# A recommendation kernel (gathers, pair products, two MLPs): half tiles, remainders from PSUM, a new stage order

## The chip, the cores and the metric

The kernel runs on one core of one Trainium2 chip. The metric is the device time of one execution, in microseconds, lower is better. The input has 512 samples, so the core works on four tiles of 128 samples. All data are float32.

## The reference

For each of 512 samples: 13 dense values pass a bottom MLP (512, 256, 128, relu after each layer). 26 tables of 12500 rows of 128 values are looked up, one row each. The dense result and the 26 rows are 27 vectors of 128; their 351 pairwise dot products, with the dense result ahead of them (479 values), pass a top MLP.

```python
dense_out = _mlp(dense, [bw0, bw1, bw2], [bb0, bb1, bb2])
sparse_embeds = emb_tables[jnp.arange(NUM_SPARSE)[None, :], sparse]
features = jnp.concatenate([dense_out[:, None, :], sparse_embeds], axis=1)
inter = jnp.einsum('bnd,bmd->bnm', features, features)
interacted = inter[:, _TRIU[0], _TRIU[1]]
concat = jnp.concatenate([dense_out, interacted], axis=-1)
out = _mlp(concat, [tw0, tw1, tw2, tw3, tw4], [tb0, tb1, tb2, tb3, tb4])   # 1024, 1024, 512, 256, 1
```

`_mlp` is `relu(x @ W + b)`, layer after layer. The indices drawn can lie above 12499 and are clamped.

## The kernel before, in words

Each wide product of the top MLP is done in three products of float32r operands: high part by high weights, high part by the weights' remainder, and remainder of the activations by high weights (L423). A "high part" is the value rounded by a cast (ScalarE makes whi, L651; VectorE makes hhi, Xhi), and a remainder is the value minus its high part, by VectorE (wlo L565, hlo L626, Xlo L592).

**Stages.** `stages()` (L89) writes out one list, ORDER, by hand; each of TensorE, VectorE and ScalarE walks that same list and does its own part of a stage. Stages are: BT, B0, B1, B2 (bottom MLP, TensorE and a relu on ScalarE); W p (split of weight piece p of 17, each 128 x 1024); F k j (transposes of up to four gathered tables of tile k to a PSUM bank psT, and the copy into FT, VectorE for even j and ScalarE for odd); D k (dense result into FT); G k c (pair products of 32 of the 128 samples, four samples to a product, "grams", with the copies out; tile 0 does them in two passes, GL for the first 14 tables and GH for the others); X k (split of the pair products); M k layer n part (products into one of two PSUM banks psO, with ScalarE's copy to z, L685, at the end of each group); A k layer half (transposes of z, four relus with bias on ScalarE, L636, split on VectorE, L624 and L626); M3 k (last wide layer; VectorE adds the bias and takes the dot product with tw4, L601 and L603).

**Gathers.** POOL issues 104 indirect DMAs (L346), one per tile and table: 128 rows of 512 bytes into one of 18 buffers. The one that reuses a buffer waits for the transposes of the gather that held it (L345).

**Copies of pair products.** `take_pairs` (L495): a gram chunk fills two banks of psG, and there are two such pairs. VectorE and ScalarE each copy two of the four samples of each product: two copies to `low` (L509, 14 rows and columns), ten to X (L518). SyncE then moves five groups of rows of `low` into X by DMA once a tile (`move_low`, L294), and VectorE splits X after that.

**Weights.** SyncE loads the 17 pieces of 512 KB through five buffers `raw`; piece p waits for the remainder of piece p - 5 (L313). SyncE also holds back the last pieces behind a gather and behind the first `move_low`.

## Time and profile before

| | us |
|---|---|
| median of three runs | 212.18 |
| lowest, highest | 211.04, 214.29 |
| span of the profiled execution | 211.2 |

No time of its own is shown for the profiled execution apart from its span; the span runs from the first to the last instruction of the core. Of it, TensorE's products are busy 178.0 us, VectorE 110.8, ScalarE 102.9, POOL 108.8. In the rows below, PE is TensorE, PEld its weight loads, DVE is VectorE, ACT ScalarE, POOL GpSimd and SP SyncE. A row of a timeline gives start and duration in us, engine, line, operation, output and inputs with their shapes, the number of instructions merged, and in brackets the idle time before it with what ended it. The records of consecutive products overlap, so the distance of their starts, not their length, is what one costs.

### The profile page before, as it was taken

The page shows a single profiled execution, that of the slowest core. Times are in us where ns is not written, and L with a number is a line of the kernel's source. Part 1 is how long each engine was busy: PE and PEld are TensorE (multiplying, and loading weights), DVE is VectorE, ACT ScalarE, POOL GpSimd, SP SyncE. Part 2 cuts the span into 40 slices and gives each one's busy share as a digit, 9 for nine tenths or more (in the row PEclk, how much of TensorE's full clock was granted, in tenths as well). Part 3 has the DMA queues.
Part 4 walks back from the last instruction along what each step waited for, and adds up shares of the span by engine and source line. Part 5 has one row for each costly group of instructions (what it writes and reads, how often), then busy time and mean ns, then how long its engine had stood idle before and what let it go on. Part 6 is the DMA issues. An engine that isn't in the chain of part 4 may idle for free.

```text
span 211.2 us, 3084 instructions
## 1 busy us (share of the span) xinstructions
PE 178.0 (84%) x988; PEld 144.9 (69%) x988; DVE 110.8 (52%) x358; ACT 102.9 (49%) x335; POOL 108.8 (52%) x111
## 2 busy tenths in 40 slices
PE   1886879329949999796999999599999949999973
PEld 1433359119927888785888897489889937888962
DVE  4437079314798814883671188655226882260333
ACT  2835266213994615993343099445226961431430
POOL 3788787778778777777777777157100000000000
PEclk9996799856988999999999999999999996999999
DMA  4998755389463322434333333214100000000000
GB/s 115 354 368 245 250 140 142 50 204 295 64 199 52 47 41 50 59 49 65 50 54 54 54 54 54 40 23 55 25 0 0 6 11 1 0 0 3 0 0 0
DMA packets 8605, 17.26 MB, mean 82 GB/s; under 512 B 2759, under 2 KB 4199, under 8 KB 8590
## 3 DMA queue, kind: packets, MB, share of 16 engines
q0 software_dynamic: 3328, 6.82, 20.3%
q1 hardware_dynamic: 4974, 10.21, 14.3%
q8 instruction: 8, 0.13, 0.2%
...
## 4 chain that ended last, share of the span: by engine, by line
PE 47%; ACT 14%; DVE 5%; issue 2%; SPq 1%; DMA 1%; DVEq 0%; ACTq 0%
PE psO L425 36%; ACT X L518 7%; ACT low L509 3%; PE psT L372 3%; PE psT L436 3%; PE psT L483 3%; PE psG L395 2%; ACT z L636 2%; SPq L301 1%; DVE X L518 1%; DVE hlo L626 1%; ACT z L685 1%; DMA X<-low 1%; DVE hhi L624 1%; DVE low L509 1%
## 5 line engine op out<-in xcount | busy, mean ns | idle before, releaser
L346 POOL DMA_INDIRECT emb<-in_tables,rows x104 | 107.9, 1038 | 39.1 <-issue 29.6
L425 PE MATMUL psO<-whi,hhi 128*128 128x512 f32 (+1 forms) x104 | 41.5, 399 | 5.7 <-DVE hlo L626 5.6
L395 PEld LDWEIGHTS psG<-FT 128*123 128x123 f32 x320 | 37.6, 195 | 3.9 <-DVE X L518 1.8
L395 PE MATMUL psG<-FT 128*123 128x104 f32 x320 | 38.2, 278 | 2.4 <-ACT X L518 1.1
L425 PE MATMUL psO<-whi,hlo 128*128 128x512 f32 (+1 forms) x104 | 39.8, 382 | 0.0
L425 PE MATMUL psO<-wlo,hhi 128*128 128x512 f32 (+1 forms) x104 | 39.6, 381 | 0.0
L636 ACT ACTIVATE z<-psT,vec 128x128 f32<-128x128 f32 x80 | 23.0, 369 | 17.9 <-PE psT L436 17.8
L565 DVE TENSOR_TENSOR wlo<-raw,whi 128x1024 fp32r<-128x1024 f32 x17 | 20.2, 1224 | 19.3 <-ACT whi L651 19.3
L685 ACT COPY z<-psO 128x512 f32<-128x512 f32 (+1 forms) x21 | 11.9, 568 | 36.6 <-PE psO L425 34.2
L518 ACT COPY X<-psG 16x16 f32<-16x16 f32 (+4 forms) x160 | 26.2, 185 | 5.0 <-PE psG L395 3.3
L518 DVE COPY X<-psG 16x16 f32<-16x16 f32 (+4 forms) x160 | 26.4, 181 | 4.0 <-PE psG L395 2.1
L372 PE MATMUL psT<-ident,emb 128*128 128x128 f32 x104 | 18.1, 285 | 10.6 <-DMA emb<-in_tables,rows 10.6
L425 PEld LDWEIGHTS psO<-whi,hhi 128*128 128x128 f32 x104 | 19.9, 191 | 9.7 <-DVE hlo L626 6.8
L372 PEld LDWEIGHTS psT<-ident,emb 128*128 128x128 f32 x104 | 13.1, 143 | 16.6 <-DMA emb<-in_tables,rows 7.8
L624 DVE CAST hhi<-z 128x256 fp32r<-128x256 f32 x32 | 9.4, 294 | 25.7 <-ACT z L636 25.3
L425 PEld LDWEIGHTS psO<-whi,hlo 128*128 128x128 f32 x104 | 20.0, 192 | 3.7
L425 PEld LDWEIGHTS psO<-wlo,hhi 128*128 128x128 f32 x104 | 19.9, 192 | 3.0
L492 DVE COPY FT<-psT 128x512 f32<-128x512 f32 (+1 forms) x16 | 11.1, 691 | 19.9 <-PE psT L372 19.7
L492 ACT COPY FT<-psT 128x512 f32<-128x512 f32 (+2 forms) x16 | 9.1, 568 | 19.1 <-PE psT L372 19.1
L651 ACT CAST whi<-raw 128x1024 fp32r<-128x1024 f32 x17 | 17.1, 1051 | 0.0
L509 ACT COPY low<-psG 14x112 f32<-14x112 f32 x32 | 11.4, 355 | 9.0 <-PE psG L395 8.6
L509 DVE COPY low<-psG 14x112 f32<-14x112 f32 x32 | 11.1, 346 | 7.8 <-PE psG L395 7.2
...
## 6 DMA issues: line engine op xcount, KB each, us to landing
...
emb<-in_tables,rows POOLq DMA_INDIRECT x104, 3.4
...
```

The costliest lines, as they stand in the source:

```text
L346: nc.gpsimd.indirect_dma_start(out=emb[:, n % RING, :], out_offset=None, in_=tables, in_offset=bass.IndirectOffsetOnAxis(ap=rows[:, n:n + ...
L372: last = nc.tensor.transpose(ps[:, P * a:P * a + P], emb[:, n % RING, :], ident[:, :])
L395: last = nc.tensor.matmul(psG[m % 2][0:GROWS, g // 4, GCOLS * (g % 4):GCOLS * (g % 4) + GCOLS], FT[:, b:b + 4, :].rearrange("p b f -> p (b ...
L425: last = nc.tensor.matmul(psO[j % 2][:, 0:width], a, b, start=(t == 0 and i == 0), stop=(t == kt - 1 and i == 2))
L492: return copy(FT[:, :, 1 + fs[0]:1 + fs[0] + len(fs)], psT[n % 2][:, 0:P * len(fs)].rearrange("p (f b) -> p b f", f=len(fs))).then_inc(t_p ...
L509: last = copy(at(low, b), pairs(b)[32 * b:32 * b + NLOW, 0:NLOW])
L518: last = copy(at(X[32 * q:32 * q + r, t0:t1], b), pairs(b)[32 * b:32 * b + r, j + t0:j + t1])
L565: nc.vector.tensor_tensor(wlo[layer][:, t, :], raw[:, s[1] % RAW, :], whi[layer][:, t, :].bitcast(F32), ALU.subtract).then_inc(w_lo_made, 1)
L624: nc.vector.tensor_copy(hi[:, a:a + 2], h[:, a:a + 2]).then_inc(h_hi_made, 1)
L636: return nc.scalar.activation(dst, src, ACT.Relu, bias=vec[0:dst.shape[0], col:col + 1])
L651: nc.scalar.copy(whi[layer][:, t, :], raw[:, s[1] % RAW, :]).then_inc(w_hi_made, 1)
L685: nc.scalar.copy(dst, psO[O_JOB[s[:4]] % 2][:, 0:width]).then_inc(z_put, 1)
```

## The change

A half tile is 64 samples (SUB). A gather now takes two tables for 64 samples (partitions 0 to 63 and 64 to 127): still 104 of them, 13 for a half tile, through 20 buffers. FT and `low` hold 64 samples. A half tile's grams are two chunks of eight products (G s 0, G s 1), which together fill psG, now one buffer of four banks. EL s copies the low part and EX s the high part, each for both chunks in one (two and ten copies per engine); only half tile 1 uses the two passes GL and GH. `move_low` runs eight times, X s splits 64 columns of the three sets in two instructions.

Weights: no ring, each piece has its place in `raw`; pieces 0 to 11 are issued at once, then the wide row (1.5 MB: all biases of the top MLP and tw4, broadcast), `move_low(0)`, and the last five pieces after the bottom MLP. For pieces 0 to 11 TensorE multiplies the rounded weights with the identity into PSUM, and VectorE subtracts from there: pieces 0 to 7 in two pairs of banks of psG, 8 to 11 in the two banks of psO.

Top MLP: Z moves psO to z with the bias added, on VectorE. A: ScalarE's relu goes from psT straight into hhi, one instruction of 512 columns. L: VectorE makes hlo from psT by max and subtraction.

The order of stages is written anew, and feature copies of half tiles from 2 on are ScalarE's except the last (13th gather).

```diff
-RING = 18
-RAW = 5
+SUB = P // 2
+F_FROM = [0, 4, 8, 12, 13]
+RING = 20
+VIA_PSUM = 12
+VIA_G = 8
...
     order = [("BT",), ("B0", 0), ("B0", 1), ("B0", 2), ("B0", 3), ("W", 0), ("W", 1), ("B1", 0), ("W", 2),
-             ("W", 3), ("W", 4), ("F", 0, 0), ("F", 0, 1), ("B1", 1), ("W", 5), ("F", 0, 2), ("B2",), ("D", 0),
...
+             ("F", 0, 0), ("W", 3), ("B1", 1), ("W", 4), ("F", 0, 1), ("B2",), ("W", 5), ("D0", 0), ("W", 6),
+             ("F", 0, 2), ("W", 7), ("F", 0, 3), ("DS",), ("G", 0, 0), ("G", 0, 1), ("EL", 0), ("EX", 0), ("D0", 1),
+             ("W", 8), ("F", 1, 0), ("W", 9), ("X", 0), ("W", 10), ("F", 1, 1), ("W", 11), ("GL", 1, 0), ("GL", 1, 1),
+             ("EL", 1), ("M", 0, 0, 0, 0, 1), ("F", 1, 2), ("M", 0, 0, 1, 0, 1), ("F", 1, 3), ("GH", 1, 0),
+             ("GH", 1, 1), ("EX", 1), ("X", 1)]
...
+        first = [m(0, 0, 1, 4), z(0, 0), f[0], m(0, 1, 1, 2), a(0, 0), m(0, 1, 2, 4), lo(0, 0), z(0, 1), f[1], d]
+        order += first + w[0:1]
+        order += [m(1, 0, 0, 1), a(0, 1), m(1, 0, 1, 4), lo(0, 1), w[1], f[2], m(1, 0, 4, 8), z(1, 0), f[3], w[2]]
         if k == 0:
+            order += [m(1, 1, 0, 2), a(1, 0), lo(1, 0), g[0], g[1], g[2], g[3], w[3], w[4], d2, m(1, 1, 2, 4), f2[0],
+                      m(1, 1, 4, 8), z(1, 1), g[4], f2[1], m(2, 0, 0, 1), a(1, 1), lo(1, 1), m(2, 0, 1, 4),
+                      m(2, 0, 4, 6), f2[2], f2[3], g2[0], g2[1], g2[2], g2[3], m(2, 0, 6, 8), z(2, 0), g2[4]]
         elif k + 1 < TILES:
+            order += [g[0], g[1], m(1, 1, 0, 1), a(1, 0), lo(1, 0), g[2], m(1, 1, 1, 4), f2[0], g[3], d2,
+                      m(1, 1, 4, 8), z(1, 1), f2[1], f2[2], m(2, 0, 0, 1), a(1, 1), lo(1, 1), g[4], m(2, 0, 1, 2),
+                      f2[3], g2[0], g2[1], g2[2], m(2, 0, 2, 4), m(2, 0, 4, 8), g2[3], z(2, 0), g2[4]]
...
+        if k + 1 < TILES:
+            order += [("M", k + 1, 0, 0, 0, 1), a(2, 0), lo(2, 0), ("M", k + 1, 0, 1, 0, 1), ("M3", k), ("Y", k)]
...
+def by_act(s):
+    return s[2] != 3 if s[1] >= 2 else s[2] % 2 == 1
...
 SyncE
+            for p in range(VIA_PSUM):
+                load_piece(p)
+            sp.dma_start(wide[:, :], wide_row.partition_broadcast(P)).then_inc(wide_loaded, 16)
+            move_low(0)
+            sp.wait_ge(bottom_product, 8)
+            sp.wait_ge(bottom_out, 8)
+            sp.wait_ge(idx_step, 3)
+            for p in range(VIA_PSUM, PIECES):
+                load_piece(p)
+            for s in range(1, SUBS):
+                move_low(s)
...
 TensorE, grams of half tile s
+                    if s == 0:
+                        pe.wait_ge(w_lo_made, VIA_G)
+                    elif kind == "GH":
+                        pe.wait_ge(low_taken_dve, s + 1)
+                        pe.wait_ge(low_taken_act, s + 1)
+                    else:
+                        pe.wait_ge(g_taken_dve, s)
+                        pe.wait_ge(g_taken_act, s)
...
 TensorE, weight pieces
+                elif s[0] == "W" and s[1] < VIA_PSUM:
+                    pe.wait_ge(ident_r_made, 1)
+                    pe.wait_ge(w_hi_made, p + 1)
+                    if p < 2:
+                        pe.wait_ge(bottom_out, 5)
+                    else:
+                        pe.wait_ge(w_lo_made, p - 1 if p < VIA_G else p)
...
+                    for n in range(2):
+                        last = nc.tensor.matmul(ps[:, n, :], ident_r[:, :], whi[layer][:, t, BANK * n:BANK * n + BANK],
+                                                start=True, stop=True)
+                    last.then_inc(w_hi_in_psum, 1)
...
 VectorE
+                    if p < VIA_PSUM:
+                        dve.wait_ge(w_hi_in_psum, p + 1)
+                        hi = w_bank(p).rearrange("p n c -> p (n c)")
...
+                    nc.vector.tensor_tensor(wlo[layer][:, t, :], raw[layer][:, t, :], hi,
+                                            ALU.subtract).then_inc(w_lo_made, 1)
...
+                elif s[0] == "X":
+                    dve.wait_ge(low_moved, 16 * LOW_MOVES * (n + 1))
...
+                elif s[0] == "Z":
+                    nc.vector.tensor_tensor(z_of(k, layer, n), psO[:, O_JOB["M", k, layer, n] % 2, 0:at.stop - at.start],
+                                            wide[:, bias + at.start:bias + at.stop], ALU.add).then_inc(z_put, 1)
+                elif s[0] == "L":
+                    dve.wait_ge(h_hi_made, L_JOB[s] + 1)
+                    nc.vector.scalar_tensor_tensor(
+                        out=hlo[layer][:, at, :].rearrange("p a b -> p (a b)"),
+                        in0=psT[bank][:, 0:P * (at.stop - at.start)], scalar=0.0,
+                        in1=hhi[layer][:, at, :].bitcast(F32).rearrange("p a b -> p (a b)"),
+                        op0=ALU.max, op1=ALU.subtract).then_inc(h_split, 1)
...
 ScalarE
-                    nc.scalar.copy(dst, psO[O_JOB[s[:4]] % 2][:, 0:width]).then_inc(z_put, 1)
...
+                    nc.scalar.activation(hhi[layer][:, at, :].rearrange("p a b -> p (a b)"),
+                                         psT[bank][:, 0:P * (at.stop - at.start)], ACT.Relu).then_inc(h_hi_made, 1)
```

For the last tile the new order after `first` and the line behind it is m(1, 1, 0, 1), a(1, 0), lo(1, 0), m(1, 1, 1, 8), z(1, 1), m(2, 0, 0, 1), a(1, 1), lo(1, 1), m(2, 0, 1, 4), m(2, 1, 0, 4), m(2, 0, 4, 8), z(2, 0), m(2, 1, 4, 6), a(2, 0), lo(2, 0), m(2, 1, 6, 8), z(2, 1), a(2, 1), lo(2, 1), M3, Y. In an m, the numbers are layer, column half, first and last block of 128 inputs; f, g and d are those of half tile 2k + 2, f2, g2 and d2 those of 2k + 3, and g stands for G 0, G 1, EL, EX, X.

## Rows read from the trace of the kernel before

**Rows 1.** The page: busy time, share of span and instructions of each engine
```profile
PE 178.0 (84%) x988; PEld 144.9 (69%) x988; DVE 110.8 (52%) x358; ACT 102.9 (49%) x335; POOL 108.8 (52%) x111
```

**Rows 2.** Windows: bounds, length, busy PE, PEld, DVE, ACT, POOL, clock, DMA share, GB/s
```profile
10.00:20.00 10.00, 7.51 (x16) 3.37 (x16) 6.17 (x6) 5.33 (x7) 8.17 (x7) 0.86 0.93 322
18.60:24.80 6.20, 6.20 (x9) 2.58 (x10) 1.70 (x2) 0.72 (x1) 4.98 (x5) 0.56 0.87 273
47.00:61.50 14.50, 11.40 (x78) 10.48 (x77) 9.62 (x45) 10.72 (x45) 11.35 (x11) 0.85 0.71 206
61.50:100.25 38.75, 35.55 (x199) 29.82 (x200) 24.97 (x81) 22.97 (x81) 29.74 (x30) 0.96 0.35 53
134.50:173.10 38.60, 35.82 (x218) 31.04 (x218) 21.39 (x83) 20.08 (x77) 7.57 (x8) 1.00 0.11 17
```

**Rows 3.** Timeline of TensorE's products, 0 to 61 us
```profile
7.91 6.59 PE L456 MATMUL psO<-g,b 128*128 128x512 f32 x8
...
18.77 6.20 PE L456 MATMUL psO<-g,b 128*128 128x512 f32 x8
...
46.41 0.45 PE L372 MATMUL psT<-ident,emb 128*128 128x128 f32 x1 [3.83 <-DMA emb<-in_tables,rows]
...
47.96 5.19 PE L395 MATMUL psG<-FT 128*123 128x104 f32 x32
```

**Rows 4.** Timeline of ScalarE, 0 to 30 us
```profile
6.80 2.42 ACT L636 ACTIVATE g<-psG,vec 128x512 f32<-128x512 f32 x4 [0.95 <-PE psG L450]
9.10 2.01 ACT L651 CAST whi<-raw 128x1024 fp32r<-128x1024 f32 x2
...
28.17 0.69 ACT L636 ACTIVATE D<-psG,vec 128x512 f32<-128x512 f32 x1 [1.54 <-PE psG L463]
```

**Rows 5.** Timeline of POOL: two gathers
```profile
9.19 0.95 POOL L346 DMA_INDIRECT emb<-in_tables,rows  x1 [0.30 <-issue]
10.44 1.79 POOL L346 DMA_INDIRECT emb<-in_tables,rows  x1 [0.31 <-issue]
```

**Rows 6.** Groups by line and shape: count, busy us, mean ns, idle before
```profile
L636 ACT ACTIVATE z<-psT,vec 128x128 f32<-128x128 f32 x80 | 23.0, 369 | 17.9 <-PE psT L436 17.8
L565 DVE TENSOR_TENSOR wlo<-raw,whi 128x1024 fp32r<-128x1024 f32 x17 | 20.2, 1224 | 19.3 <-ACT whi L651 19.3
...
L509 DVE COPY low<-psG 14x112 f32<-14x112 f32 x32 | 11.1, 346 | 7.8 <-PE psG L395 7.2
...
L492 DVE COPY FT<-psT 128x512 f32<-128x512 f32 x12 | 8.6, 718 | 10.9 <-PE psT L372 10.6
...
L518 DVE COPY X<-psG 24x24 f32<-24x24 f32 x32 | 6.2, 193 | 0.4
...
L636 ACT ACTIVATE g<-psG,vec 128x512 f32<-128x512 f32 x4 | 2.4, 688 | 0.9 <-PE psG L450 0.9
...
L601 DVE TENSOR_TENSOR psT<-psT,wide 128x256 f32<-128x256 f32 x4 | 1.7, 433 | 2.7 <-PE psT L483 2.7
```

**Rows 7.** The chain that ended last, in order of time: start, us, what
```profile
61.52 4.61 PE psO L425 x12
...
111.48 2.75 PE psO L425 x12
...
134.52 3.71 PE psO L425 x15
...
173.13 5.29 PE psO L425 x15
```

**Rows 8.** Timeline of VectorE: last low copies of tile 1, and Xhi
```profile
94.06 0.70 DVE L509 COPY low<-psG 14x112 f32<-14x112 f32 x2
...
99.64 0.23 DVE L590 CAST Xhi<-X 128x128 fp32r<-128x128 f32 x1 [3.09 <-DMA X<-low]
```

**Rows 9.** Timeline of SyncE: the store of the result
```profile
209.21 0.37 SPq L329 DMA_DIRECT2D out<-y  x1
```

More of the change, by code:

```diff
@@ L153, in f_put, with columns, kt_of @@
+G_JOB = {s: n for n, s in enumerate(s for s in ORDER if s[0] in ("G", "GL", "GH"))}
+assert [s[1:] for s in Z_JOB] == [s[1:] for s in O_JOB] == [s[1:] for s in A_JOB] == [s[1:] for s in L_JOB]
+def columns(k, layer, n):
+    width = BANK // 2 if (k, layer) == (TILES - 1, 2) else BANK
+    return slice(width * n, width * (n + 1))
+def kt_of(layer):
+    return 4 if layer == 0 else 8
+def by_act(s):
+    return s[2] != 3 if s[1] >= 2 else s[2] % 2 == 1
 def f_put(s):
@@ L373, in features, with gram @@
                 last.then_inc(full, 1)
[L375 to L377 removed]
+            def gram(stage):
+                kind, s, c = stage
                 if c == 0:
[L380 to L381 removed]
+                    jobs = range(F_LOW if kind == "GL" else FJOBS)
+                    for bank, count in sorted(dict(f_put(("F", s, j)) for j in jobs).items()):
@@ L398, in gram @@
                 last.then_inc(g_full, 1)
             def product(s):
-                _, k, layer, n, part = s
+                _, k, layer, n, t0, t1 = s
                 j = O_JOB[s[:4]]
-                if j >= 2 and part == 0:
+                if j < 2 and t0 == 0:
+                    pe.wait_ge(w_lo_made, VIA_PSUM)
+                elif t0 == 0:
                     pe.wait_ge(z_put, j - 1)
-                kt = CUTS[layer][-1]
-                for t in range(CUTS[layer][part], CUTS[layer][part + 1]):
+                at = columns(k, layer, n)
@@ L407, in product @@
+                ps = psO[:, j % 2, 0:at.stop - at.start]
+                for t in range(t0, t1):
                     if layer == 0:
@@ L430, in turn @@
+                    if last_t:
+                        last.then_inc(o_full[j % 2], 1)
             def turn(s):
-                _, k, layer, half = s
-                pe.wait_ge(z_put, O_JOB["M", k, layer, half] + 1)
+                _, k, layer, n = s
+                pe.wait_ge(z_put, Z_JOB["Z", k, layer, n] + 1)
                 ps, full = t_bank(s)
-                src = z2 if layer == 2 else z
-                for a, at in enumerate(range(columns(s).start, columns(s).stop, P)):
-                    last = nc.tensor.transpose(ps[:, P * a:P * a + P], src[:, at:at + P], ident[:, :])
+                src = z_of(k, layer, n)
@@ L437, in turn @@
+                for i in range(src.shape[1] // P):
+                    last = nc.tensor.transpose(ps[:, P * i:P * i + P], src[:, P * i:P * i + P], ident[:, :])
                 last.then_inc(full, 1)
@@ L692, in _ @@
-                    col = (C_TB0, C_TB1, C_TB2)[layer] + columns(s).start // P
-                    for a, at in enumerate(range(columns(s).start, columns(s).stop, P)):
-                        last = relu(dst[:, at:at + P], psT[n % 2][:, P * a:P * a + P], col + a)
-                        if a % 2:
-                            last.then_inc(h_put, 1)
+                    nc.scalar.activation(hhi[layer][:, at, :].rearrange("p a b -> p (a b)"),
+                                         psT[bank][:, 0:P * (at.stop - at.start)], ACT.Relu).then_inc(h_hi_made, 1)
```

488 lines of the change are left out of this document (229 added, 259 removed), and 4 rows, old and new, of the table order.

## The prediction

> **What bounds the kernel now.** First the page's busy times and its chain: TensorE is busy 84% of the span [rows 1] and leads the chain that ended last. Then the windows by stage, to see what the average hides. From 61.5 us on, each tile keeps TensorE busy for 35.8 us of 38.6 [rows 2]: that is the bound, with one stall of about 2.8 us per tile. Ahead of 61.5 it is something else: TensorE works 11.4 of the last 14.5 us there, at a granted clock of 0.85 [rows 2]. So the third look is TensorE's timeline before 61.5: the two B1 groups take 6.6 and 6.2 us (the second at a granted clock of 0.56 [rows 2], mostly 1.2 GHz), the last transposed gather of tile 0 is waited for until 46.4, then come the high grams, their copies and the X split, and the first full product starts at 61.52 [rows 3]. ScalarE's timeline of that stretch shows that its relus of B0 end at 9.2, the first two weight casts at 11.1, and that of D at 28.86 [rows 4]. POOL's shows gathers of 0.95 us, and of 1.79 at 10.44, where VectorE subtracts two SBUF operands for the first weight pieces [rows 5].
>
> **The change, part by part. New operations, priced.** Grams' copies: with half tiles, one copy takes what two chunks gave, so counts halve and elements double. A copy of 24 elements costs 193 ns and one of 112 costs 346 [rows 6]: 1.74 ns an element. A low copy (224) is then 0.54 us, the high ones (48, 32, 16) 0.235, 0.21 and 0.18. For one half tile an engine does two low (1.1 us) and ten high (2.2 us): 3.3, so 6.6 per tile, against 8 low of 0.346 and 40 high of up to 0.193 before: 10. Move out of PSUM with the bias: 433 ns for 256 columns and 1224 for 1024 [rows 6] give 0.70 for 512. ScalarE's relu straight into hhi is the 688 ns of the 512-wide ACTIVATE, in place of four of 369 that overlap [rows 6]; the VectorE remainder is 0.70 as well. The trace has no weight remainder out of PSUM: from below it is bounded by ScalarE's cast of the same width, 1.0 (2.01 for two [rows 4]), from above by four times the 433 ns of the 256-wide add with PSUM on both sides, 1.73; I take 1.22, what it costs out of SBUF, since that is the same operation and width. Its 24 identity products of 512 columns are new on TensorE: 0.23 us each at the high clock (2.75 for twelve), 0.38 where the clock starts low (4.61 for twelve) [rows 7]. Per piece, with the weight load and the drain, I take 0.8 to 1.0 from cast to readable PSUM (bounds: 0.5 for two bare products, 1.3 for two with a weight load and a drain of 0.25 each at the low clock).
>
> **The start, walked in program order.** This is where I choose: the edit is cheap by its busy time (24 products, 5.5 to 9 us on an engine that idles here), but TensorE takes its stages in order, and ScalarE and VectorE follow the same list, so each piece is a relay of cast, product, subtraction.
> (a) B1(0) started at 7.91 [rows 3]. Now the products of pieces 0 and 1 stand ahead of it, and the second cast ends at 11.1 [rows 4]: B1(0) starts at 11.7, 3.8 late, and ends at 18.3.
> (b) ScalarE takes relu 0.7, then casts pieces 2 and 3 (1.05 each); TensorE must do both products and four transposes before B1(1), which starts near 21.8. It takes 6.2 us at the low clock (the group at 18.77) or half at the high one; its end b is 25.0 to 28.2. I take 27.
> (c) Relu 0.9 with the wait, cast of piece 4 1.05, its product and F(0,1) 1.2, B2 1.9, relu 0.7: D is ready at b + 5.8 = 32.8 (28.86 before).
> (d) The first gram, which now borrows its PSUM banks from the pieces, waits for eight remainders. After D: cast 1.05, product 0.75, then VectorE's remainders of 5, 6 and 7 (3.7), D0 (0.2) and F(0,2) (0.72 [rows 6]): gram at b + 12.2 = 39.2. Then 32 passes 3.5 (5.19 where they began at the low clock [rows 3]), low 1.1, high 2.2: 46.0.
> (e) Pieces 8 to 11 share one pair of banks, so nothing overlaps: cast 1.05, product 1.0, remainder 1.22, product 1.0, remainder 1.22, product 1.0, F(1,1) with its copy 1.0, cast 1.05, product 1.0: 9.6. The low grams of half tile 1 3.5, two first products with F(1,2), F(1,3) and their copies 2.8, high grams 3.5, their copies 2.2, X 0.65: in all 22.2. The first full product starts at 68.2, against 61.52 [rows 7]: **+6.7 us**.
> Gathers don't bind this: twelve subtractions no longer hold POOL, gather 25 is issued near 36 and lands near 40, and it is asked for near 60. The twelve pieces (6.3 MB) are now issued without waits on remainders; at the 322 GB/s of [rows 2] they have landed by 25, well ahead of the casts of pieces 5 to 11. POOL's ring of 20 then stops it for some 5 us until F(1,2); it regains this, since 26 gathers of 1.25 take 32.5 us of a tile of 40.
> SBUF — State Buffer of the Trainium skill (Who interferes with whom) says that a VectorE instruction with two SBUF inputs contends with a GpSimd one that reads SBUF; by it alone the edit would bring every early gather forward, and by that rule the first rival below would be the outcome.
>
> **The loop.** TensorE's work per tile stays: 96 products, 46 transposes, 64 gram passes, the last layer: 35.8 us [rows 2]. The question is its stalls. In a middle tile I find three. First, the grams wait for the copy of the 13th gather, which stands on VectorE behind the move out of z(1,0): 0.2 + 0.7 + 0.35 after the product, 1.2 us. Second, the grams of the second half tile wait for its last feature copy, behind L(1,1) and X(s): in time from the tile's start, TensorE is through at 25.7, A(1,1) ends at 25.85, L 26.6, X 27.2, copy 27.6: 1.8 us. Third, L(2,0) stands behind X(t), which waits for five low moves: from the last low copy's end (94.77) to Xhi (99.64) it was 4.85 us [rows 8]. Grams end 31.0, low copies 32.2, rows moved 37.0, X 37.7, L 38.4, TensorE through at 37.2: 1.2 us. Together 4.2: tile = 40.0 us, in place of 38.6. In tile 0 the remaining five pieces ride on ScalarE and VectorE too: z(1,1) stands behind two remainders and the high copies (2.2), the second grams' feature copy (0.9), z(2,0) behind the high copies with only 1.4 us of product to cover them (1.9), the last layer (2.2), one smaller (0.3): 7.5, and the clock starts low once more (12 products in 4.6 us where 2.75 is normal [rows 7]: 1.9). Tile 0 = 45.2.
> The last tile has no gathers or grams: 24.4 us of work with its first products done ahead, some 1.5 of stalls around z and L, and a tail from the last product of 2.8 to y and 2.0 for storing (from 209.21 to the span's end [rows 9]): 30.7.
> Sum: 68.2 + 45.2 + 2 x 40.0 + 30.7 = 224.1, against the profiled span of 211.2; the median shown stands 1.0 above this span. I give **224**.
>
> **Rivals.** A, the other side: **the start is bound by gathers**, as the wait until 46.4 suggests [rows 3], and their freeing decides. Then the first full product comes when gather 25 (landed 40) has gone through high grams, copies and X, 6.3 us: 46 to 47, and the total is 46.5 + 45.2 + 80 + 30.7 = 202. It decides if the relay of pieces ends before the gather lands at 40, that is if it costs under 0.8 us a piece from piece 2 on. Against it: three engines need over 1.0 each by rows, and B1 stands twice between. Chance 0.1.
> B: **the loop's stalls close**. The copies fall by a third, and ScalarE loses some 7 us per tile. If feature copies and L arrive in time, three tiles run at 35.8 and the total is 68.2 + 37.7 + 71.6 + 29.5 = 207; with half of the stalls, 214. For it: each stall rests on a wait of 1 to 2 us, within the error of durations that no row shows. Against it: VectorE has taken over the moves out of PSUM, and three of its instructions wait in line. Chance 0.25, of it 0.1 faster and 0.15 within 2%.
> C: **the clock stays low**. Where TensorE idled 2.8 us ahead of 173.13, fifteen products took 5.29 us, against 3.71 at 134.52 [rows 7]. If its sparse work between b and 68 runs low (grams 5.19 for 32 passes, as at 47.96 [rows 3]) and one stall per tile does the same, it is +4 at the start and 3 x 1.6: 233. Chance 0.13.
> TensorE: Matmul & The Clock Gate of the Trainium skill (Part 4) says that transposes don't count as busy for the clock as products do; by it the relay's gaps weigh more, and C's 233 would be the sum.
> The forecast has 0.52, its own range 216 to 230.
>
> **How the numbers follow.** Within 2% is about what a measurement can tell from no change. Faster by more: 0.1 of A and 0.1 of B, 0.2. Same: 0.15 of B and 0.03 of the forecast's low edge, 0.18. Slower: 0.62. The range for 8 in 10 reaches down to B's 207 and up to 230: it leaves out A, a little of B and half of C.
>
> **What would show it.** Right: B1(0) near 11.7, D near 32, first gram near 39, first full product near 68, gather 25 landed 20 us before its transposition, gathers at 0.95 beside the remainders, tile period near 40 with waits of TensorE on VectorE's FT copy and L. Wrong: the first full product before 60, or tile periods under 37.5. TensorE's busy time should be some 5 to 8 us above 178.

## The result, and the profile after

| | before | after |
|---|---|---|
| median, us | 212.17 (4 runs) | 240.60 (238.57 to 242.02, 4 runs) |
| profiled span, us | 211.2 | 240.1 |

The ratio is 1.1315, with a 95% interval of 1.1252 to 1.1379: the changed kernel is 13% slower. The forecast was 224.0 with a range up to 230, so the sign was right and the size was not: 28.4 us lost where 12 were expected. Ratios here and below leave disturbed, slower runs out, medians do not, and the traces of e3, e6, e9 and e12 are of such runs; where they differ, the ratio decides.

The page of the changed kernel: the busy line that answers to [rows 1], and the granted clock in 40 slices of 6 us.

```profile
PE 192.0 (80%) x980; PEld 154.1 (64%) x980; DVE 92.0 (38%) x215; ACT 72.3 (30%) x165; POOL 101.4 (42%) x112
...
PEclk9999997755557599999968999998999999999999
```

VectorE and ScalarE work less than before (92 and 72 in place of 111 and 103), as the change's bigger copies promise. TensorE is busy 14 us longer with about the same number of products. Its clock row says why: digits 5 to 7 from 36 to 84 us, and a dip at 120 us. The prediction had named 5 to 8 us for the 14.

The windows of the changed kernel, columns as in [rows 2]: the B1(1) stretch, the first grams, the pieces' relay, the second half tile's grams, then tiles 0, 1 and 2, each from its first product with Xhi to the next tile's (which starts 0.1 to 0.2 us before the bound of the row).

```profile
21.50:28.00 6.50, 5.08 (x16) 2.61 (x16) 2.95 (x3) 2.23 (x4) 4.97 (x6) 1.00 1.05 406
38.60:47.10 8.50, 5.29 (x32) 5.11 (x32) 4.01 (x14) 3.04 (x13) 4.72 (x5) 0.75 0.26 50
47.10:58.20 11.10, 6.30 (x17) 4.11 (x18) 5.06 (x8) 4.50 (x5) 5.66 (x6) 0.50 0.69 231
58.20:77.80 19.60, 16.25 (x76) 14.91 (x74) 5.63 (x16) 3.32 (x13) 6.61 (x7) 0.59 0.19 50
77.80:125.40 47.60, 40.84 (x219) 34.22 (x220) 20.65 (x47) 17.58 (x40) 26.37 (x26) 0.89 0.19 38
125.40:168.30 42.90, 38.77 (x219) 32.63 (x219) 15.76 (x45) 12.93 (x35) 24.61 (x26) 0.94 0.20 42
168.30:209.10 40.80, 36.82 (x220) 30.95 (x219) 15.74 (x45) 12.89 (x35) 5.67 (x6) 0.99 0.06 12
```

Look at the fourth row: TensorE is busy 16.25 of 19.6 us and has a mean clock of 0.59, which is 1.2 GHz for most of it. The share of busy time looks healthy there because the work takes nearly twice its time.

TensorE's timeline of the changed kernel, which answers to [rows 3]:

```profile
14.46 5.86 PE L454 MATMUL psO<-g,b 128*128 128x512 f32 x8
...
23.56 3.59 PE L454 MATMUL psO<-g,b 128*128 128x512 f32 x8
...
38.59 5.29 PE L393 MATMUL psG<-FT 128*123 128x104 f32 x32 [2.15 <-DVE wlo L580]
48.23 1.19 PE L477 MATMUL psO<-whi,ident_r 128*128 128x512 f32 x2 [4.34 <-issue]
...
57.18 1.19 PE L477 MATMUL psO<-whi,ident_r 128*128 128x512 f32 x2 [1.72 <-ACT whi L665]
58.17 6.70 PE L393 MATMUL psG<-FT 128*123 128x56 f32 x32
69.08 5.83 PE L393 MATMUL psG<-FT 128*123 128x104 f32 x32 [0.46 <-issue]
77.84 0.80 PE L424 MATMUL psO<-whi,Xhi 128*128 128x512 f32 x1 [2.93 <-DVE Xlo L613]
```

ScalarE's timeline [rows 4] now has a wait for the load of piece 1, and D at nearly the forecast time:

```profile
12.32 1.04 ACT L665 CAST whi<-raw 128x1024 fp32r<-128x1024 f32 x1 [2.06 <-DMA raw<-in_tw]
...
31.80 0.69 ACT L658 ACTIVATE D<-psO,vec 128x512 f32<-128x512 f32 x1 [1.01 <-PE psO L461]
```

POOL's [rows 5]: the gather beside the first remainder (VectorE, 11.59 to 12.81) takes 0.95, no longer 1.79.

```profile
11.42 0.95 POOL L345 DMA_INDIRECT emb<-in_tables,rows  x1 [0.30 <-issue]
12.67 0.94 POOL L345 DMA_INDIRECT emb<-in_tables,rows  x1 [0.30 <-issue]
```

The groups of the page [rows 6]: relu into hhi, move out with the bias, remainder of the activations, low copies, and remainder of the weights out of PSUM.

```profile
L688 ACT ACTIVATE hhi<-psT 128x512 fp32r<-128x512 f32 (+1 forms) x21 | 12.1, 577 | 57.4 <-PE psT L434 57.4
...
L626 DVE TENSOR_TENSOR z<-psO,wide 128x512 f32<-128x512 f32 (+1 forms) x21 | 14.0, 666 | 33.5 <-PE psO L424 22.9
L632 DVE SCALAR_TENSOR_TENSOR hlo<-psT,hhi 128x512 fp32r<-128x512 f32 (+1 forms) x21 | 14.0, 664 | 31.4 <-ACT hhi L688 31.4
...
L519 DVE COPY low<-psG 14x224 f32<-14x224 f32 x16 | 8.7, 544 | 23.4 <-PE psG L393 23.3
...
L580 DVE TENSOR_TENSOR wlo<-raw,psG 128x1024 fp32r<-128x1024 f32 x8 | 9.7, 1216 | 19.5 <-PE psG L477 19.5
```

The chain in order of time, the first nine products of each tile [rows 7]: 2.08 is full speed.

```profile
77.84 4.21 PE psO L424 x9
...
125.39 3.45 PE psO L424 x9
...
168.34 2.53 PE psO L424 x9
...
209.14 2.08 PE psO L424 x9
```

VectorE at the end of tile 1 [rows 8]: L(2,0) starts only behind X, which waited for the row moves.

```profile
161.99 0.69 DVE L626 TENSOR_TENSOR z<-psO,wide 128x512 f32<-128x512 f32 x1 [1.00 <-PE psO L424]
164.17 0.29 DVE L611 CAST Xhi<-X 128x192 fp32r<-128x192 f32 x1 [1.49 <-DMA X<-low]
164.49 0.36 DVE L613 TENSOR_TENSOR Xlo<-X,Xhi 128x192 fp32r<-128x192 f32 x1
164.77 0.68 DVE L632 SCALAR_TENSOR_TENSOR hlo<-psT,hhi 128x512 fp32r<-128x512 f32 x1
```

The store at the end [rows 9] is issued at 238.15, 2.0 before the span ends, as before:

```profile
238.15 0.36 SPq L327 DMA_DIRECT2D out<-y  x1
```

### The profile page after: what moved, and what is told of

Same layout as the page of the kernel before. It is cut to its first block, busy times and chain, and to the rows that moved or that the text cites. A ratio compares the mean times of both kernels' runs of the same rounds, so it can differ in the third digit from the quotient of the medians.

```text
span 240.1 us, 2799 instructions
## 1 busy us (share of the span) xinstructions
PE 192.0 (80%) x980; PEld 154.1 (64%) x980; DVE 92.0 (38%) x215; ACT 72.3 (30%) x165; POOL 101.4 (42%) x112
## 4 chain that ended last, share of the span: by engine, by line
PE 68%; issue 10%; DVE 9%; ACT 5%; SPq 4%; DMA 3%; DVEq 0%; ACTq 0%
PE psO L424 31%; PE psG L393 16%; PE psT L370 4%; SPq L304 4%; PE psO L454 4%; PE psT L434 4%; PE psT L495 3%; DVE wlo L580 3%; DMA X<-low 2%; PE psG L477 2%; PE psO L477 2%; DVE z L626 1%; ACT whi L665 1%; DVE hlo L632 1%; ACT g L658 1%
## 5 line engine op out<-in xcount | busy, mean ns | idle before, releaser
L393 PE MATMUL psG<-FT 128*123 128x104 f32 (+1 forms) x288 | 39.7, 306 | 8.1 <-issue 5.3
L424 PE MATMUL psO<-whi,hhi 128*128 128x512 f32 (+1 forms) x104 | 41.7, 401 | 0.1
L688 ACT ACTIVATE hhi<-psT 128x512 fp32r<-128x512 f32 (+1 forms) x21 | 12.1, 577 | 57.4 <-PE psT L434 57.4
L507 ACT COPY FT<-psT 128x512 f32<-128x512 f32 (+1 forms) x22 | 13.4, 624 | 47.2 <-PE psT L370 47.2
L626 DVE TENSOR_TENSOR z<-psO,wide 128x512 f32<-128x512 f32 (+1 forms) x21 | 14.0, 666 | 33.5 <-PE psO L424 22.9
L632 DVE SCALAR_TENSOR_TENSOR hlo<-psT,hhi 128x512 fp32r<-128x512 f32 (+1 forms) x21 | 14.0, 664 | 31.4 <-ACT hhi L688 31.4
L424 PEld LDWEIGHTS psO<-whi,hlo 128*128 128x128 f32 x104 | 19.6, 188 | 3.7
L424 PEld LDWEIGHTS psO<-whi,hhi 128*128 128x128 f32 x104 | 19.6, 189 | 3.1 <-issue 0.5
L533 DVE COPY X<-psG 16x32 f32<-16x32 f32 (+4 forms) x80 | 15.7, 215 | 8.0 <-PE psG L393 7.0
L519 ACT COPY low<-psG 14x224 f32<-14x224 f32 x16 | 8.8, 551 | 32.3 <-PE psG L393 32.2
L533 ACT COPY X<-psG 16x32 f32<-16x32 f32 (+4 forms) x80 | 15.5, 218 | 6.8 <-PE psG L393 6.0
L580 DVE TENSOR_TENSOR wlo<-raw,psG 128x1024 fp32r<-128x1024 f32 x8 | 9.7, 1216 | 19.5 <-PE psG L477 19.5
L434 PE MATMUL psT<-ident,z 128*128 128x128 f32 x80 | 12.7, 279 | 5.5 <-DVE z L626 5.5
```

What stands on the lines that cost most here:

```text
L393: last = nc.tensor.matmul(at.rearrange("p (b j) -> p b j", b=4)[:, :, js], FT[:, b:b + 4, :].rearrange("p b f -> p (b f)")[:, 0:GROWS], FT ...
L424: last = nc.tensor.matmul(ps, a, b, start=(t == 0 and i == 0), stop=(last_t and i == 2))
L434: last = nc.tensor.transpose(ps[:, P * i:P * i + P], src[:, P * i:P * i + P], ident[:, :])
L507: copy(FT[:, :, slot:slot + w], psT[n % 2][:, 0:SUB * w].rearrange("p (f b) -> p b f", f=w)).then_inc(t_put[n % 2], 1)
L519: last = copy(low[:, :, b::4].rearrange("p j (u g) -> p j u g", u=4), pairs(b)[32 * b:32 * b + NLOW, 0:NLOW])
L533: last = copy(at.rearrange("p j (u g) -> p j u g", u=4), pairs(b)[32 * b:32 * b + r, j + t0:j + t1])
```

## The experiments

All are edits of the changed kernel, and each ratio from e1 on is to executions of the kernel before on the same chip. F is the start of the first product with Xhi ("first full product"); the tiles run from there to the next tile's; the last column is from there to the end. Tiles and F are of the profiled execution.

| kernel | median, us | ratio to before (95%) | F | tiles 0, 1, 2, last |
|---|---|---|---|---|
| kernel before | 212.2 | 1 | 61.52 | 38.7, 38.6, 40.7, 31.6 |
| changed kernel | 240.6 | 1.1315 (1.1252 to 1.1379) | 77.84 | 47.4, 42.9, 40.8, 31.1 |
| e1 SBUF remainders | 224.7 | 1.060 (1.050 to 1.070) | 61.48 | 47.4, 42.9, 40.9, 31.1 |
| e2 B1(0) first | 234.5 | 1.106 (1.096 to 1.117) | 71.46 | 47.3, 42.9, 40.8, 31.2 |
| e3 unread products | 229.3 | 1.067 (1.053 to 1.080) | 69.66 | 46.3, 42.9, 41.0, 31.3 |
| e4 one pass | 232.9 | 1.097 (1.086 to 1.108) | 71.98 | 48.1, 40.7, 40.7, 31.1 |
| e5 L ahead of X | 234.7 | 1.106 (1.093 to 1.119) | 75.75 | 45.5, 40.4, 39.8, 31.0 |
| e6 loop order | 224.0 | 1.048 (1.028 to 1.068) | 77.21 | 40.2, 37.3, 37.3, 31.0 |
| e7 start order | 228.2 | 1.076 (1.061 to 1.091) | 66.26 | 47.2, 41.8, 40.7, 31.0 |
| e8 = e6 + e7 | 213.6 | 1.006 (1.002 to 1.010) | 63.22 | 40.1, 37.2, 37.6, 31.1 |
| e9 = e1 + e6 | 207.7 | 0.962 (0.954 to 0.971) | 59.95 | 40.2, 37.3, 37.3, 31.1 |
| e10 = e9 + unread products | 203.0 | 0.964 (0.958 to 0.970) | 58.97 | 37.4, 37.2, 37.3, 31.1 |
| e11 = e10 + copies first | 200.8 | 0.953 (0.946 to 0.961) | 53.34 | 38.0, 37.3, 37.3, 31.1 |
| e12 = e3 + e5 | 223.4 | 1.046 (1.036 to 1.055) | 69.60 | 41.9, 39.8, 39.8, 31.1 |

**e1: is the loss the PSUM path?** All remainders are taken from the rounded weights in SBUF; the identity products and all waits on their banks are gone.

```diff
-                    if p < VIA_PSUM:
+                    if p < 0:
                         dve.wait_ge(w_hi_in_psum, p + 1)
-                elif s[0] == "W" and s[1] < VIA_PSUM:
+                elif s[0] == "W" and s[1] < 0:
                     if s == 0:
-                        pe.wait_ge(w_lo_made, VIA_G)
+                        pass
...
-                if j < 2 and t0 == 0:
-                    pe.wait_ge(w_lo_made, VIA_PSUM)
-                elif t0 == 0:
+                if j >= 2 and t0 == 0:
```

> The changed kernel with all 17 weight remainders subtracted out of SBUF again, no identity products, stage order unchanged. Theory R (the relay of cast, identity product and remainder, walked in program order by three engines, makes the start late): B1(0) starts near 8 instead of 14.5, D is ready near 27 instead of 32.4, the first full product comes at 54 to 60 instead of 77.8, and the total falls from 240.6 to 217 to 224. Theory K (the lower TensorE clock between 47 and 84 us costs most, whatever stands between): the gaps before the grams stay, the clock stays low, the start gains only the relay's own 4 us up to D: first full product near 70, total 233 to 236. Rival P (POOL needed the PSUM path): gathers of 1.8 us return beside the remainders, gather 25 lands near 47 and the start is bound by it: first full product still before 60.

The first full product comes 16.4 us earlier (77.84 to 61.48) and the total falls by 15.9: that is what the relay through PSUM costs in this order. Both stand just outside what was expected (54 to 60, and 217 to 224). It is not all of the loss. From 61.48 on, the loop takes 162.4 us to the end, where before it took 149.7 from 61.5 [rows 7]. TensorE's grams in e1:

```profile
30.55 6.69 PE L393 MATMUL psG<-FT 128*123 128x104 f32 x32 [0.46 <-ACT FT L505]
...
44.18 6.83 PE L393 MATMUL psG<-FT 128*123 128x56 f32 x32 [6.06 <-ACT FT L505]
...
54.90 3.66 PE L393 MATMUL psG<-FT 128*123 128x104 f32 x32 [0.46 <-issue]
61.48 0.79 PE L422 MATMUL psO<-whi,Xhi 128*128 128x512 f32 x1 [2.92 <-DVE Xlo L611]
```

The low grams wait 6.06 us for ScalarE's copy of F(1,1), which stands behind three casts, and both of the first two groups run at the low clock. POOL pays for the SBUF remainders: its gather at 47.04, beside VectorE's two remainders (45.84 to 48.19), takes twice as long. What counts is which of the two starts first: in this trace twelve gathers start while a remainder runs, and each ends 0.81 to 0.82 us behind it, while those that started ahead of one, as at 45.78, take 0.94 to 0.96. The one at 41.55, 0.02 behind a remainder's start, takes 0.94 too.

```profile
41.55 0.94 POOL L345 DMA_INDIRECT emb<-in_tables,rows  x1 [0.30 <-issue]
...
45.78 0.96 POOL L345 DMA_INDIRECT emb<-in_tables,rows  x1 [0.30 <-issue]
47.04 1.97 POOL L345 DMA_INDIRECT emb<-in_tables,rows  x1 [0.30 <-issue]
```

**e2: B1(0) ahead of the products of pieces 0 and 1,** on TensorE alone.

```diff
+            pe_order = [s for s in ORDER if s not in (("W", 0), ("W", 1))]
+            at = pe_order.index(("B1", 0)) + 1
+            pe_order[at:at] = [("W", 0), ("W", 1)]
-            for s in ORDER:
+            for s in pe_order:
```

> The changed kernel, with the identity products of pieces 0 and 1 moved behind B1(0) in TensorE's own order; ScalarE and VectorE keep theirs. Theory R: B1(0) starts near 8 instead of 14.5, so D, the first gram and the first full product all come 5 to 6.5 us earlier: total 234 to 236. Theory K: the same order, but B1(1) runs at the lower clock as it did in the kernel before (6.2 us instead of 3.6), which takes back 2.6: total 237 to 238. Rival (ScalarE's casts, which wait for the weights, bind anyway): no change, 240.

The first full product of e2:

```profile
71.46 0.80 PE L424 MATMUL psO<-whi,Xhi 128*128 128x512 f32 x1 [2.92 <-DVE Xlo L616]
```

B1(0) starts at 7.80 and everything up to the first gram comes some 6.2 us earlier (38.59 to 32.41), and so does the first full product. So the 6.7 us that B1(0) lost (14.46 for 7.80) go through to the first full product almost whole (77.84 to 71.46).

**e3: is it the clock?** 24 products that nobody reads are put in TensorE's waits: ahead of the products of pieces 8 to 11, and in the wait for the second X. They add work and take no wait away.

```diff
+            def fill(ps, count):
+                for _ in range(count):
+                    nc.tensor.matmul(ps, ident_r[:, :], whi[0][:, 0, 0:BANK], start=True, stop=True)
+            FILL = {("W", 8): 8, ("W", 9): 1, ("W", 10): 3, ("W", 11): 4, ("M", 0, 0, 0, 1, 4): 8}
```

> The changed kernel with 24 products added that nothing reads (512 columns each, placed where TensorE waits: 8 ahead of piece 8, 1, 3 and 4 ahead of pieces 9, 10 and 11, 8 ahead of the first full product). They only keep TensorE at work. Theory K: the clock is at 2.4 GHz by about 52, the low grams take 3.5 us instead of 6.7, the high grams 3.5 instead of 5.8, the first twelve products 2.8 instead of 5.4; the first full product starts at 69 to 72, total 229 to 233. Theory N (the slow grams are slow for their form, 56 columns under a full weight load, and not for the clock): the low grams stay above 6 us and the total stays within 2 us of 240.6, or rises by what the fillers add.

TensorE in e3:

```profile
57.08 3.54 PE L393 MATMUL psG<-FT 128*123 128x56 f32 x32
...
63.07 3.66 PE L393 MATMUL psG<-FT 128*123 128x104 f32 x32 [0.46 <-DVE FT L522]
66.51 2.09 PE L439 MATMUL psT<-whi,ident_r 128*128 128x512 f32 x8
69.66 0.50 PE L424 MATMUL psO<-whi,Xhi 128*128 128x512 f32 x1 [1.06 <-DVE Xlo L628]
```

The same low grams take 3.54 in place of 6.70, the high grams 3.66 in place of 5.83, and F comes 8.2 us earlier. The totals agree with a gain of this size or more: 9.0 us between the two spans, 13.8 by the ratios (0.065 of 212), and no trace shows where the further 5 lie. More work, less time: the form of these products is not what makes them slow in the changed kernel, the clock is.

**e4: half tile 1 in one pass** (G in place of GL and GH; the copies of F(1,2) and F(1,3) come ahead of it).

```diff
-             ("F", 1, 1), ("W", 11), ("GL", 1, 0), ("GL", 1, 1),
-             ("EL", 1), ("M", 0, 0, 0, 0, 1), ("F", 1, 2), ("M", 0, 0, 1, 0, 1), ("F", 1, 3), ("GH", 1, 0),
-             ("GH", 1, 1), ("EX", 1), ("X", 1)]
+             ("F", 1, 1), ("W", 11), ("F", 1, 2), ("F", 1, 3),
+             ("M", 0, 0, 0, 0, 1), ("G", 1, 0), ("G", 1, 1), ("EL", 1), ("EX", 1), ("M", 0, 0, 1, 0, 1), ("X", 1)]
```

> The changed kernel with half tile 1 in one gram pass (16 grams of all tables behind F(1,3)) in place of a low and a high pass. Theory R: the low pass's 6.5 us leave the path, and the 4.9 us of row moves that it covered come onto it behind the low copies, beside 2.0 us of high copies: the first full product comes 2 to 4 us earlier, total 236 to 239. Theory K: the one pass also starts at the lower clock, so the same. Rival (the two passes pay, because the first covers the wait for the moves and the last gather): no change or up to 2 us slower.

Better than expected (232.9, where 236 to 239 was the best case): one pass of 4.70 replaces 6.70 and 5.83, against a wait of 6.33 for the row moves that the two passes had covered (2.93). At the low clock a second pass costs more than the cover it gives. That says nothing of the full clock, where a pass costs 3.6.

**e5: L(2,0) ahead of X** in every tile.

```diff
-                      f2[3], g2[0], g2[1], g2[2], m(2, 0, 2, 4), m(2, 0, 4, 8), g2[3], z(2, 0), g2[4]]
+                      f2[3], g2[0], g2[1], g2[2], m(2, 0, 2, 4), m(2, 0, 4, 8), g2[3], z(2, 0)]
...
-            order += [("M", k + 1, 0, 0, 0, 1), a(2, 0), lo(2, 0), ("M", k + 1, 0, 1, 0, 1), ("M3", k), ("Y", k)]
+            order += [("M", k + 1, 0, 0, 0, 1), a(2, 0), lo(2, 0), g2[4], ("M", k + 1, 0, 1, 0, 1), ("M3", k), ("Y", k)]
```

> The changed kernel with one swap on VectorE: L(2,0), on which the last layer waits, ahead of X of the second half tile, which waits for the row moves. Theory S (the loop's extra time is TensorE waiting on VectorE's program order): the waits of 2.35, 1.51 and 1.37 us ahead of the last layer shrink to 0.7 or less each, 3 us together: total 237 to 238. Theory SK (those waits also let the clock fall): the last layer of tiles 0 and 1 runs in 1.4 us instead of 2.9 and 2.7, and the first products of the next tile in 2.1 instead of 3.4 and 2.5: 4 us more, total 233 to 235. Rival (the wait only moves to the next tile's first product, which needs X): no change, 240.

The last layer of tile 0 in the changed kernel, then in e5:

```profile
122.48 0.55 PE L495 MATMUL psT<-whi,hhi 128*128 128x256 f32 x1 [2.35 <-DVE hlo L632]
```

```profile
118.85 0.35 PE L495 MATMUL psT<-whi,hhi 128*128 128x256 f32 x1 [0.81 <-DVE hlo L632]
```

The wait falls by 1.5 us in tile 0 (and from 1.51 to 0.81 in tile 1), and tiles 0, 1 and 2 shorten by 1.8, 2.5 and 1.0: what goes beyond the wait is the clock. Behind the wait of tile 1 it no longer falls (behind that of tile 2 it did not before either); behind that of tile 0 it falls later and for less long (the first product takes 0.35 in place of 0.55, but the last layer still 2.43 from start to start, where tile 1's now takes 1.50). The three give 5.3 us, as the ratios do (0.0255 of 212, 5.4); F, which was 2.1 earlier in this profile, is not touched by the edit and is not counted.

**e6: the whole loop reordered.** The feature copy f[3] ahead of z(1,0), f2[3] ahead of L(1,1), X behind L(1,1), L(2,0) ahead of X, tile 0 in the order of the other tiles with the last three weight pieces ahead of the grams. The start is the changed kernel's.

```diff
-        order += [m(1, 0, 0, 1), a(0, 1), m(1, 0, 1, 4), lo(0, 1), w[1], f[2], m(1, 0, 4, 8), z(1, 0), f[3], w[2]]
-        if k == 0:
...
-        elif k + 1 < TILES:
+        order += [m(1, 0, 0, 1), a(0, 1), m(1, 0, 1, 4), lo(0, 1), w[1], f[2], f[3], m(1, 0, 4, 8), z(1, 0), w[2], w[3], w[4]]
+        if k + 1 < TILES:
...
-                      m(1, 1, 4, 8), z(1, 1), f2[1], f2[2], m(2, 0, 0, 1), a(1, 1), lo(1, 1), g[4], m(2, 0, 1, 2),
-                      f2[3], g2[0], g2[1], g2[2], m(2, 0, 2, 4), m(2, 0, 4, 8), g2[3], z(2, 0), g2[4]]
+                      m(1, 1, 4, 8), z(1, 1), f2[1], f2[2], m(2, 0, 0, 1), f2[3], a(1, 1), lo(1, 1), m(2, 0, 1, 2), g[4],
+                      g2[0], g2[1], g2[2], m(2, 0, 2, 4), m(2, 0, 4, 8), g2[3], z(2, 0)]
```

> The changed kernel with the loop's order mended in all three places: the 13th gather's copy ahead of the move out of z(1,0) in the first half tile, ahead of L(1,1) and X in the second, L(2,0) ahead of X; and tile 0 takes the middle tiles' order, with its last two weight pieces ahead of the first grams. Theory S: the tiles (77.84 to 125.39, 168.34, 209.14 in the changed kernel: 47.5, 43.0, 40.8 us) become 42 to 43.5, 37 to 39, 37 to 38: total 226 to 230. Rival C (VectorE is too full, so stalls come back elsewhere): each tile gains under 1.5 us, total 236 or more.

The tiles fall to 40.2, 37.3 and 37.3, and the total by 16.6. Against the kernel before, tile 0 is 1.5 longer, tiles 1 and 2 are 1.3 and 3.4 shorter, and from F to the end it takes 145.7 us for 149.7. So the new operations in this order take 4 us less than the old ones in theirs, and the changed kernel's order hid it; how much of the 4 is the operations' and how much the order's, these runs do not separate.

**e7: a new order of the start that keeps the PSUM path.** B1(0) first as in e2, grams of half tile 0 behind piece 5, pieces 6 to 11 behind them in three pairs of banks in turn, one pass for half tile 1.

```diff
+             ("F", 0, 0), ("W", 3), ("B1", 1), ("W", 4), ("F", 0, 1), ("B2",), ("W", 5), ("D0", 0), ("F", 0, 2),
+             ("F", 0, 3), ("G", 0, 0), ("G", 0, 1), ("DS",), ("EL", 0), ("EX", 0), ("D0", 1), ("F", 1, 0), ("W", 6),
+             ("W", 7), ("F", 1, 1), ("W", 8), ("X", 0), ("F", 1, 2), ("W", 9), ("W", 10), ("F", 1, 3), ("W", 11),
+             ("G", 1, 0), ("G", 1, 1), ("EL", 1), ("EX", 1), ("M", 0, 0, 0, 0, 1), ("M", 0, 0, 1, 0, 1), ("X", 1)]
...
+            return (psO[:, :, :], psG[:, 0:2, :], psG[:, 2:4, :])[(p - 5) % 3]
```

> The changed kernel with its loop as it is and another start, PSUM remainders kept: TensorE takes B1(0) ahead of the first identity products, pieces 6 to 11 come behind the first grams, pieces from 5 on rotate over three pairs of banks, and half tile 1 is one gram pass. Theory R (the cost is the order, not the path through PSUM): gather 25 has landed by 40, the second grams start by 44, the first full product by 56: total 215 to 221, less than with remainders out of SBUF (224.7), where the gathers are held. Theory K: the clock is still low ahead of the second grams and for the first twelve products, which costs up to 5 us of it: the upper end. Rival Q (the 24 products and their hand-overs cost by themselves, in any order): the first full product is no earlier than the 61.5 of the run with remainders out of SBUF, total 225 or more.

A miss. The first grams start at 30.69, 7.9 us earlier, but six casts still stand in one queue on ScalarE between copies, the last product of a piece runs at 50.39, and then:

```profile
53.20 6.00 PE L396 MATMUL psG<-FT 128*123 128x104 f32 x32 [1.62 <-DVE wlo L586]
66.26 0.80 PE L427 MATMUL psO<-whi,Xhi 128*128 128x512 f32 x1 [5.63 <-DVE Xlo L619]
```

The grams still wait for the last piece, run at the low clock, and the row moves now lie bare (5.63). What rival Q named came out: F is no earlier than the 61.5 of e1, and the total is over 225. With the PSUM path kept, no order that I wrote reached the F of e1, so it stays open whether one can.

**e8: both orders together.**

> Both new orders together. If start and loop are independent, the gains add: 240.6 less 20 to 25 for the start and 10 to 14 for the loop, 202 to 210, that is at or under the kernel before (211.2 on this chip). If half tiles, bias on VectorE or the single gram buffer cost by themselves, it stays above 213.

27 us less than the changed kernel and within 2% of the kernel before, but above the 202 to 210 expected: the tiles came as expected, F did not (63.22, with the second grams at 6.30 for 32). The expectation named 213 as the mark of costs in the half tiles, the bias on VectorE or the single gram buffer. It is just passed, but the tiles, 40.1, 37.2 and 37.6, are nearly those of e6, and the excess lies in F.

**e9: SBUF remainders (e1) with the loop of e6.**

> The start of e1 (all remainders from SBUF) with the loop order of e6. If the loss of the start and the loss of the loop are independent (theory A): first full product at 61.5 as in e1, then the tiles of e6, 40.2, 37.3 and 37.3, and its end of 31.0, in all 207.2 (range 205 to 210), 2 to 3% under the kernel before. If an earlier start only moves the loop into waits on the gathers (rival W): tiles of 41 and more, in all 211 or later, no gain over the kernel before.

The expected sum of 207.2 is one of a trace, and this trace ends at 205.7, since F came 1.5 earlier; its executions took 202.1 to 208.0, median 207.7. In ratios, e1's gain of 0.072 and e6's of 0.084 would leave 0.976, and 0.962 was measured: the parts add up, if anything better, and this version beats both kernels: its longest execution, 208.0, is under the shortest, 209.2, of the kernel before on the same chip. From F to the end it takes 145.8 us, against 149.7 before.

**e10: e9 with 26 unread products** (4 ahead of F(0,2), 2 ahead of F(0,3), 10 ahead of the low grams, 10 in the wait for the second X).

```diff
+            FILL = {("F", 0, 2): 4, ("F", 0, 3): 2, ("GL", 1, 0): 10, ("M", 0, 0, 0, 1, 4): 10}
```

> As e9, with 26 unread products in the start that keep TensorE at work ahead of the first grams, ahead of the low grams and in the wait for the second X. Theory K (the granted clock is what the grams lose): low grams 3.5 for 32 where e1 had 6.83, the first grams under 5, first full product at 55 to 58, in all 201 to 204. Rival N (the last gathers and row moves bind, the clock hides behind them): the low grams faster but the first full product still at 60 or later, in all 206 or more.

The median is lower than e9's, but the ratios, 0.962 and 0.964, do not tell the two apart: these products bought nothing in the total that is shown. Between the traces tile 0 does fall, from 40.2 to 37.4, behind the ten in the wait for the second X. The ten ahead of the low grams did nothing, and TensorE in e10, and then in e11, says why:

```profile
35.95 2.54 PE L433 MATMUL psO<-whi,ident_r 128*128 128x512 f32 x10
41.76 6.83 PE L389 MATMUL psG<-FT 128*123 128x56 f32 x32 [3.25 <-ACT FT L517]
```

```profile
36.14 2.57 PE L433 MATMUL psO<-whi,ident_r 128*128 128x512 f32 x10
38.55 3.54 PE L389 MATMUL psG<-FT 128*123 128x56 f32 x32
```

**e11: e10 with the copies of F(1,0) and F(1,1) ahead of the casts of pieces 8 to 11.**

```diff
-             ("W", 8), ("F", 1, 0), ("W", 9), ("X", 0), ("W", 10), ("F", 1, 1), ("W", 11), ("GL", 1, 0), ("GL", 1, 1),
-             ("EL", 1), ...
+             ("F", 1, 0), ("F", 1, 1), ("W", 8), ("X", 0), ("W", 9), ("GL", 1, 0), ("GL", 1, 1),
+             ("W", 10), ("W", 11), ("EL", 1), ...
```

> As e10, with the copies of F(1,0) and F(1,1) ahead of the casts of pieces 8 to 11 on ScalarE. In e1 the low grams waited 6.06 us for that copy, which stood behind three casts. If the order of ScalarE binds there (theory O): low grams start 2 to 3 earlier than in e10 and the first full product comes 1.5 to 3 earlier, in all 199 to 203. If the ring of gathers or the first grams' end binds (rival G): within 0.7 of e10.

The edit also puts pieces 10 and 11 behind the low grams. The same ten products with full clock stand ahead of the same grams in both. Where 3.25 us of waiting lay between them, the grams took 6.83; where nothing did, 3.54. F comes 5.6 us earlier than in e10, more than expected, and the total is the best measured: 200.8, a ratio of 0.953, some 2.2 us under e10. That the kernel as a whole is faster than e10 is not quite shown, as the two intervals overlap; the two traces, which stand 5.0 apart, are of e11's shortest execution and one of e10's longest. The windows of 41.7 to 48.4 us, e10's and then e11's, show the clock at 0.50 and at 1.00, though TensorE is busier in the first:

```profile
41.70:48.40 6.70, 6.64 (x33) 6.68 (x33) 3.33 (x5) 0.88 (x1) 5.48 (x5) 0.50 0.94 324
```

```profile
41.70:48.40 6.70, 4.36 (x31) 3.56 (x31) 4.52 (x6) 1.40 (x3) 5.23 (x5) 1.00 1.04 367
```

**e12: e3 and e5 together, the changed kernel with its two clock losses mended.**

> The changed kernel with both the 24 unread products of e3 and the order of e5 (L(2,0) ahead of X). If the two parts of the miss are independent (theory A): e3's 229.3 less e5's gain of 6.0, 223 to 224, with the first full product near 69.7 and tiles of 45.5, 40.4 and 39.8, which is the prediction's own account of the start and the loop. If the loop's clock falls were a consequence of the cold start (rival D): the tiles of e3 (46.3, 43.0, 41.0) already held the gain, and the time stays at 227 or more.

223.4, as expected, with tiles of 41.9, 39.8 and 39.8 and a clock of 1.00 from 58 us on:

```profile
58.20:69.60 11.40, 9.87 (x74) 8.60 (x73) 4.66 (x16) 3.33 (x13) 5.93 (x7) 1.00 0.33 90
69.60:111.50 41.90, 36.69 (x219) 30.73 (x220) 20.75 (x47) 17.60 (x40) 25.91 (x26) 1.00 0.21 43
111.50:151.30 39.80, 36.38 (x220) 30.61 (x219) 15.74 (x45) 12.95 (x35) 24.65 (x26) 1.00 0.21 45
```

## Why the prediction was right in sign and wrong in size

**Prices.** The new operations cost what the rows of before had given: low copy 0.544 for 0.54, move with the bias 0.69 for 0.70, relu 0.69, remainder 0.69 for 0.70, remainder out of PSUM 1.22 for 1.22. None of the miss is here.

**(a) and (b), B1.** B1(0) started at 14.46, not 11.7, since piece 1 was loaded 2.06 us after ScalarE asked for it; the forecast took its cast as in [rows 4], where no piece was waited for. The late start was given back by chance: B1(1) ran at the full clock (3.59 for a forecast of 5.2) and ended at 27.15, where 27 was forecast. e2 shows that B1(0)'s delay was real and on the path.

**(c)** D at 32.5 for 32.8, right. **(d)** First gram at 38.6 for 39.2, right in time; its 32 passes were priced at 3.5 and took 5.3 (+1.8).

**(e) is the step that failed.** Its order was right, its clock was not: it priced grams and products at the high clock. The relay of pieces 8 to 11 took 11.1 for 9.6 (+1.5: each product pair 1.19 in place of 0.70 at the full clock, with one longer wait for a cast). The low grams took 6.7 for 3.5 (+3.2), the two first products with F(1,2) and F(1,3) 4.2 for 2.8 (+1.4), the high grams with the drain 5.9 for 3.5 (+2.4). With the first gram's +1.8, less 0.6 for its earlier start and 0.1 on the copies, that is +9.6, and F came at 77.84 where 68.2 was forecast. I had the price of 5.19 for 32 passes at the low clock in [rows 3] and set it aside for rival C with +4 at the start. e3 shows the cause: with the clock up, the same list of stages gives F at 69.66, within 1.5 of the 68.2.

**The loop.** The stalls in TensorE's middle tiles came near their forecasts: 0.99 for 1.2, 1.46 for 1.8, and 1.51 and 1.37 for 1.2 at the last layer. In tile 0 they were 1.83, 0.64, 1.90 and 2.35 for 2.2, 0.9, 1.9 and 2.2. Not forecast was the clock after the last of them: the next tile's nine products took 3.45 and 2.53 for 2.08. The last layer itself took 2.90 and 2.74 in tiles 0 and 1 and 1.66 in tile 2. So the tiles came out 2.2, 2.9 and 0.8 over their forecasts (tile 0's already held 1.9 of low clock), the last one 0.4. With the start, 9.6 + 2.2 + 2.9 + 0.8 + 0.4 = 15.9, to a rounding the whole distance from 224.1 to the span of 240.1. An execution's time stands 1.9 above its span (242.02 for 240.1); the prediction named 1.0 for this and then left it out of its 224. e5 shows this part: mending one wait gave back that wait and, in tile 0 in part, the clock behind it. e12 shows both together: 223.4 measured, where 224.0 was forecast. That the two agree so closely is partly chance: F is 1.4 late in it, and tile 0 is 3.3 short of 45.2, since it has neither the 1.9 of low clock nor all of the stall at the last layer.

**Rivals.** A fell: the first full product waited for no gather, and the relay took 2.6 to 3.8 us a piece for pieces 8 to 11, where A needed under 0.8. Its bound was not idle, though: in e1 and e11, without the relay, TensorE does wait for gathers in the start. B fell as a forecast for this order; it had 35.8 us per tile with all stalls closed and 214 in all with half of them, which is 37.9 per tile, and e6's 37.3 in the middle tiles show that an order for the latter exists. C was the right mechanism, at 0.13, and too small: +4 at the start, where 9.6 was measured. Listing what the stretch holds would have given 7.2 from rows of before: three groups of grams at 1.7 more each [rows 3], and eight identity products and six first products at 0.15 more each [rows 7]. Of the 2.4 left, 1.5 is that the low grams took 6.7 and not 5.19.

**Gathers beside remainders, and waits in a loop.** A gather beside a remainder with both operands in SBUF took up to 1.99 where it started behind the remainder (e1), beside one out of PSUM 0.94 to 0.95. SBUF — State Buffer of the Trainium skill (Who interferes with whom) has the two contend only in the first case, and the traces agree. The gain was real and off the path. Waits ahead of a group went with the low clock in it: 3.25 us in e10 with 6.83 for 32 passes, none in e11 with 3.54; and in the loop 2.35 us of wait with a product of 0.55, 0.81 with one of 0.35 (e5). TensorE: Matmul & The Clock Gate of the Trainium skill (Part 1, HAM oscillation) says that waits for data inside a loop let the array fall back to the low clock, and recommends an order of the loop that keeps it busy; these runs agree.

**Left open.** Grams that began at the low clock mostly stayed at it to their end (6.70 and 5.83, 6.83 in e1 and e10, 6.00 in e7; e4's, at 4.70, did not), through 16.25 busy us of 19.6 in the changed kernel, while in e11 a stretch with 4.36 busy of 6.7 had it full. What this hangs on was not tried. Nor was a version of e11 that leaves out the unread products, so how much of its gain is the copies' order alone is not known.
